# Early images and vote halves split over two DMA queues

### What does this kernel compute?

```python
# stage one; x is (8, 128, 32, 32), vote is (1024 pixels, 89*30 rho/theta cells), 32 work channels
y     = conv1x1(x, W_to, b_to)
total = maximum(vote.sum(axis=0), 1.0)
ht    = einsum('bcp,pq->bcq', relu(y), vote) / total
z     = conv_along_rho(ht, W_filt) + b_filt                 # 9 taps
z     = relu(batchnorm(z, gamma_f, beta_f))
iht   = einsum('bcq,pq->bcp', relu(z), vote) / 32
h2    = conv3x3(concatenate([y, iht]), W_cat) + b_cat
x1    = batchnorm(x + conv1x1(h2, W_from, b_from), gamma, beta)
# stage two: haar_dwt, fusion conv, spatial and channel gates, projection, haar_idwt, + x1
```

### Which lines change?

SyncE still loads the first and third image and the first half of each third of the votes, then the rho weights and the other four images. The second and fourth image and the second half of each third are now issued by ScalarE, behind its two small loads and ahead of its first wait. Semaphores, buffers, bytes and all computation stay as they are.

```diff
+        def votes_from(c, half):
+            return ins["votec"][:, KOFF[c][KH]:CHOFF[c + 1]] if half else ins["votec"][:, KOFF[c][0]:KOFF[c][KH]]
+
...
             def load_votes(c, half):
-                a = KOFF[c][KH * half]
-                b = CHOFF[c + 1] if half else KOFF[c][KH]
-                load(half_of(raw, c, half), ins["votec"][:, a:b], f"votes_in{c}_{half}")
-
-            for b in range(J):
+                load(half_of(raw, c, half), votes_from(c, half), f"votes_in{c}_{half}")
+
+            for b in range(0, J, 2):
                 load(X[:, b, :], ins["x"][b], f"x_in{b}")
             for c in range(NCH):
-                for half in range(2):
-                    load_votes(c, half)
+                load_votes(c, 0)
             load(w_rho[:, :, :], ins["w_rho"], "w_rho_in")
             for b in range(J, B):
                 load(X[:, b, :], ins["x"][b], f"x_in{b}")
...
             act.dma_start(wto[:, :], ins["wto_t"]).then_inc(sem("wto_in"), 16)
             act.dma_start(vec[:, :], ins["vecs"]).then_inc(sem("vec_in"), 16)
+            for b in range(1, J, 2):
+                act.dma_start(X[:, b, :], ins["x"][b]).then_inc(sem(f"x_in{b}"), 16)
+            for c in range(NCH):
+                act.dma_start(half_of(raw, c, 1), votes_from(c, 1)).then_inc(sem(f"votes_in{c}_1"), 16)
             act.wait_ge(sem("vec_in"), 16)
```

### What does the profiler show before the change?

The page is one execution under the profiler, slowest core; times in us unless marked ns, Lnnn a source line. Parts: engine busy times, 40 slices in busy tenths (PEclk is TensorE's granted clock), DMA queues, the critical chain, the costliest instruction groups (busy, mean ns, idle before and its releaser), DMA issues.

```text
span 120.7 us, 2851 instructions; the slowest of 8 cores (119.6 to 120.7 us)
## 1 busy us (share of the span) xinstructions
PE 106.4 (88%) x1190; PEld 72.2 (60%) x1190; DVE 63.0 (52%) x145; ACT 55.4 (46%) x105; POOL 19.0 (16%) x49
## 2 busy tenths in 40 slices
PE   6998999879999999989999899999997888898600
PEld 3421389638699769734689788766742246684400
DVE  0000496977653264858934960380059996223480
ACT  0005495236562135366993900570045997831600
POOL 7500000000000000000000000010069100590490
PEclk9999999999999999999999999999999999999965
DMA  2899999999999759999999548900000000000004
GB/s 67 207 284 312 304 319 294 371 301 243 253 234 343 310 118 246 242 249 394 335 311 326 221 114 225 374 17 5 5 0 5 0 0 0 0 0 0 5 8 179
DMA packets 6872, 21.81 MB, mean 181 GB/s; under 512 B 1152, under 2 KB 1544, under 8 KB 6856
## 3 DMA queue, kind: packets, MB, share of 16 engines
q1 hardware_dynamic: 6424, 21.42, 58.5%
q10 hardware_dynamic: 432, 0.16, 0.5%
HBM read 21.06 MB, written 0.52 MB: 179 GB/s over the span
## 4 chain that ended last, share of the span: by engine, by line
PE 54%; DMA 12%; issue 8%; DVE 8%; ACT 7%; SPq 5%; POOL 3%; POOLq 1%; DVEq 0%; ACTq 0%
PE psum L698 14%; DMA raw<-votec 12%; PE psum L777 12%; PE psum L687 8%; PE psum L638 5%; SPq L484 5%; ACT devs L1076 3%; PE psum L763 2%; PE psum L845 2%; PE psum L651 2%; PE psum L598 2%; PE psum L860 1%; PE psum L607 1%; DVE zst L1232 1%; ACT ht L939 1%
## 5 line engine op out<-in xcount | busy, mean ns | idle before, releaser
L687 PE MATMUL psum<-ht,w_rho_r 128*128 128x360 f32 (+1 forms) x72 | 13.1, 334 | 0.6 <-ACT ht L939 0.6
L687 PEld LDWEIGHTS psum<-ht,w_rho_r 128*128 128x128 f32 x72 | 11.9, 188 | 2.7 <-DVE w_rho_r L1273 1.0
L638 PE MATMUL psum<-ring,rT 128*128 128x200 f32 (+3 forms) x96 | 12.6, 283 | 0.3 <-DVE ring L1211 0.3
L569 POOL PARTITION_ALL_REDUCE inexact<-rest x1 | 0.5, 547 | 76.0 <-ACT image_piece L973 76.0
L607 PE MATMUL psum<-rT 128*128 128x512 f32 x34 | 10.8, 428 | 1.3 <-DVE X L1362 1.2
L638 PEld LDWEIGHTS psum<-ring,rT 128*128 128x128 f32 x96 | 11.6, 190 | 0.7 <-ACT rT L939 0.4
L698 PE MATMUL psum<-pad,w 32*32 32x512 f32 x288 | 11.0, 599 | 0.0
L1076 ACT ACTIVATE devs<-X,small 128x1024 f32<-128x1024 f32 x8 | 9.2, 1153 | 2.0 <-DVE small L1367 2.0
L698 PE MATMUL psum<-pad_i,w 32*32 32x512 f32 x288 | 10.1, 596 | 0.0
L777 PE MATMUL psum<-tiles_later,zT 120*128 120x128 f32 (+4 forms) x56 | 10.1, 334 | 0.0
L1362 DVE SCALAR_TENSOR_TENSOR X<-psum,vec,X 128x1024 f32<-128x1024 f32 x8 | 9.8, 1279 | 0.3 <-PE psum L829 0.3
(11 more groups left out here) (169 smaller groups left out, 154.9 us busy)
## 6 DMA issues: line engine op xcount, KB each, us to landing
image_piece<-rest SPq DMA_DIRECT2D x9, 552.0 KB, 12.8
X<-x SPq DMA_DIRECT2D x8, 512.0 KB, 12.7
back_piece<-rest SPq DMA_DIRECT2D x4, 552.0 KB, 11.4
tiles_first_in<-votet SPq DMA_DIRECT2D x4, 450.0 KB, 10.9
tiles_later_in<-votet SPq DMA_DIRECT2D x2, 570.0 KB, 7.8
raw_piece<-rest SPq DMA_DIRECT2D x2, 552.0 KB, 10.9
tiles_later_in<-votet SPq DMA_DIRECT2D x2, 510.0 KB, 10.7
raw<-votec SPq DMA_DIRECT2D x2, 440.0 KB, 12.1
```

The lines of the kernel that those rows point to most:

```text
L638: mm = nc.tensor.matmul(out_[:, :, a * TH:b * TH], rT[:, l, k, g, :], votes_of(ring, u, k).rearrange("p (t q) -> p t q", t=RB), start=(k = ...
L687: mm = nc.tensor.matmul(o[:, c0:c0 + n], w_rho_r[:, wl, s, :], ht4[:, hl, b, ZSEG - n:ZSEG], start=first, stop=(s == 2 and hl == 1))
```

### What were the times without the change?

| | |
|---|---|
| median of 3 runs | 123.0 us (122.41 to 123.17) |
| profiled execution | 122.61 us, span of its slowest core 120.7 us |
| busy share: TensorE, VectorE, ScalarE, GpSimd | 88%, 52%, 46%, 16% |
| bytes moved, mean rate over the span | 21.81 MB, 181 GB/s |
| an image | 512 KB in 128 rows |
| vote halves, in order of issue | 400, 360, 440, 440, 500, 480 KB, 128 rows each |
| rho weights; vector table; projection weights | 192 KB; 16.5 KB; 16 KB, 128 rows each |
| vote halves, from issue to landing | 10.2 to 14.6 us |

### What was predicted before the run?

Loads were taken to pace the kernel until 24 us, TensorE and its neighbours after. 123.0 us plus 2.7 us, between image and vote delays of 2.9 and 2.4 us, gave 125.7 us, 8 in 10 between 122.9 and 128.0 us.

### What happened to the run time?

Change in run time: +3.2%.

The kernel got slower: 126.94 us (median of 5 runs, 126.46 to 127.69) against 123.0 us (5 runs, 122.41 to 123.52) of the kernel before. The ratio is 1.032, 95% interval 1.027 to 1.037.

The account below looks back on a forecast made before the run.

Parts of the forecast that it names:

- the two queues take turns packet by packet: At the kernel's start: whatever a packet's size, each load of 128 rows costs its queue the same number of turns.
- The delay of image four: On ScalarE's queue: it ends beside SyncE's second vote half, 400 + 440 KB more ahead, 2.9 us later at 0.30 MB/us.
- both lie on the path: Before the Hough products: the delays of the fourth image, 2.9 us, and the last vote half, 2.4 us, both count.
- 2.7 us as a value between two delays: Loss up to the third Hough product's copy: 2.7 us, taken between 2.9 us (fourth image) and 2.4 us (last vote half).
- The last vote half: On ScalarE's queue: it ends beside image five, 192 + 512 KB more ahead, 2.4 us later than 21.4 us.
- The clock was named as a risk: Between first and second image: TensorE would stand for some microseconds and could lose its granted clock; no size given.
- nothing behind it gives this back: After the third Hough product's copy: work bound by TensorE and its neighbours gives nothing back; later loads have slack.
- The other side, that two queues draw more than one: Loads from 6 us on: 371 GB/s, ending about 2.9 us sooner, 122.5 us; chance of over 1% faster 0.12.

### Why was the prediction right, and where it was not?

**The main cause is the order in which loads are served, and the small loads at the head of ScalarE's queue make it so.** The first Hough product, TensorE's first multiplication by votes, needs the first four images, and with the change image four came 3.4 us later. The prediction said that the two queues take turns packet by packet, whatever a packet's size, so that a load costs its queue turns by its rows. This step was right: from 3 to 15 us the two queues of the slowest core moved 623 packets each, but 2.09 MB on SyncE's and 1.24 MB on ScalarE's. So a 16.5 KB table takes as many turns of its queue as an image of 512 KB beside it, as both have 128 rows. Image two, third on ScalarE's queue, came beside the first vote half, and image four, fourth on it, beside the second of SyncE's. With the table moved to SyncE's queue and all else as changed, the ratio to the kernel before fell from 1.032 to 1.008 (1.004 to 1.012), and image two was back at 7.4 to 9.6 us instead of 11.1 to 12.9 us.

The Trainium skill says in "DMA: Bandwidth & Descriptors", section "Queues, rings and completion order", that each DMA engine goes round the queues that have work, packet by packet. The trace agrees: before the change the table, issued at 1.17 us, landed at 9.0 us beside an image that landed at 8.5 us, and with it the two packet counts are equal.

**The delay of image four was forecast at 2.9 us; it was 3.4 us** in the mean of the eight cores (11.8 to 15.2 us), and 3.8 us from slowest core to slowest core (12.02 to 15.80 us). The forecast took 840 KB (0.86 MB) more to go ahead of image four, at 0.30 MB/us. The rate was not what missed: from 3 to 15 us 3.33 MB moved on the slowest core, 3.32 MB before. The amount was. Until image four had landed a core had moved 3.62 MB in the mean, and 2.60 MB before the change: 1.01 MB more, which at the same rate is 3.4 us. The mechanism was right, the term too small.

**The step that failed is the sum: "both lie on the path", and 2.7 us as a value between two delays.** The last vote half did land about as late as forecast, near 23.9 instead of 21.4 us. But the Hough products, begun late because of image four, reached it only at 25.9 us, where its copy waited for no load. Of two delays that meet, the one that arrives later counts alone; a mean of both has no meaning. With the images alone on the second queue and every vote half back on SyncE's, the ratio was still 1.027. With the vote halves alone moved it was 1.033: image four came late there too, at 14.1 to 16.3 us, since the halves took turns with the images, and on the slowest core a late first vote half held TensorE for another 1.1 us.

**The clock was named as a risk and left out of the sum.** TensorE waited 4.0 us for image two on the slowest core, and its granted clock then stood at 0.50 from 12 to 18 us. Image four to first Hough product took 4.58 us there and 3.49 us on the cores that kept 1.00. On that core the account closes: 3.8 us late image and 1.1 us clock make 4.9 us; its span is 4.7 us longer than the slowest one before. In the mean of the eight cores that stretch took 4.0 us, 0.5 us more than before; with the 3.4 us of the image this is the 3.9 us by which the first Hough product starts later. As forecast, nothing behind it gives this back: the span of every core ends 104.7 to 105.0 us after that start, before the change 104.8 to 105.5 us. Two cores that got image four at the same time, 15.80 and 15.82 us, show the clock by itself: their first Hough products start at 20.38 and 19.69 us, and their spans are 125.4 and 124.6 us. So in this one execution about 1 us of the slowest core's loss is the clock's, by an estimate from these rows.

How much of the measured median time it makes is open. With the projections in the order one, three, two, four, which kept 1.00 on most cores, the ratio was 1.029 (1.025 to 1.033); the two measurements of the change gave 1.032 and 1.036, with intervals that overlap it. Cores differ in when their images land, and the slowest of them sets the time in either case.

**The other side, that two queues draw more than one, did not happen.** From 3 to 15 us 3.33 MB moved on the slowest core, 3.32 MB before. In its section "Issuing engines are not separate DMA queues" the same page of the Trainium skill says that loads started by different engines run on the same 16 DMA engines and interleave. The trace agrees, with these two numbers. What the second queue brought was another order, and the old order was the order of need. The 122.5 us that the prediction gave for this side does not follow from loads that end 2.9 us sooner: handed on whole, these would give 120.1 us, and no reason was given for handing on 0.5 us.

The time, 126.94 us, lies 1.2 us above the 125.7 us that were forecast, inside the range to 128.0 us. The delay of the image, the value between two delays and the clock were all taken too low, so it is the width of the range that held the time, and not terms that offset each other.

### What carries over to other kernels?

Where transfers already fill the DMA engines, a second queue changes which load is served when, not how much is served. Count rows and not bytes ahead of each load on each queue: a tiny load of 128 short rows in front costs as many turns as a large one beside it. When two delays meet at one engine, take the later of the two, and look in the profile whether TensorE's granted clock falls behind the new gap.

### What had not been expected of the hardware

TensorE's clock fell on some cores and not on others of one execution: idle gaps of 3.0 and 3.2 us before image two left it at 1.00, those of 3.7 to 4.6 us were followed by a lower clock on every other core. The length of the gap alone does not tell it, though. When the change was measured a second time, a gap of 3.9 us left the clock at 1.00 on one core; with only the vote halves moved, gaps of 2.0 us before image three cost it on two cores; with the projections reordered, gaps of 2.4 to 2.6 us cost it on three cores and left it at 1.00 on others.

Six matmuls of ones, put in to hold the clock, held it until the Hough products and made the kernel slower (ratio 1.051 against 1.036 beside it): on the slowest core TensorE paused for 0.62 us some 16 us later, the clock fell to 0.50 behind the pause, and the next 18 matmuls took 4.16 instead of 3.23 us. With half as many added instructions the pause came six matmul instructions further on, so at the same place in the count of them. That added instructions can cost time so far from their place was seen here; what TensorE lacks there was not shown.
